# A fused attention and experts block: row loop written out, key squares after the value copy, two pieces of VectorE work moved

## The diff under test

The loop over the first seven rows is a Python loop, so the program has each row's instructions once. In a KV job ScalarE copies the keys to `raw_k`, then the values to `v_hi`, and then squares the keys from `raw_k` in SBUF and no longer from the slot in PSUM; a new semaphore `k_squared` holds VectorE's key variance until the squares are there. On VectorE the first job of step 0 (ST0) comes ahead of the clamp and magnitudes of the last group's outputs. The chain of small operations for the next group's norms starts in step 7, behind SP1, and no longer behind KV2 in step 8, and is dealt out over steps 7 to 11.

```diff
@@ -146,7 +146,7 @@
             n += len(sum(body_jobs(True, prep, proj, True, proj and g == G - 2, False), []))
         return half, n
 
-    with fori(0, B - 1) as b:
+    for b in range(B - 1):
         half, n = rest(b, False)
         engine.body(b + 1, 0, Jobs(half, n), pj=True)
     half, n = rest(B - 1, True)
@@ -484,6 +484,8 @@
         ro_mag = sem("ro_mag")
         ro_sum = sem("ro_sum")
         ro_done = sem("ro_done")
+        raw_k_copied = sem("raw_k_copied")
+        k_squared = sem("k_squared")
         rq_mag = sem("rq_mag")
         rq_sum = sem("rq_sum")
         rq_done = sem("rq_done")
@@ -711,10 +713,13 @@
                     t0, n = KV_TILES[j]
                     r = rows_of(t0)
                     o = w[0:r, 0:n * 2 * D].rearrange("p (t n) -> p t n", n=2 * D)
-                    nc.scalar.activation(raw_k[0:r, t0:t0 + n, :], o[:, :, 0:D], ACT.Copy)
+                    row = self.kv_home(j)[0]
+                    nc.scalar.activation(raw_k[0:r, t0:t0 + n, :], o[:, :, 0:D], ACT.Copy).then_inc(raw_k_copied, 1)
+                    nc.scalar.activation(v_hi[0:r, vp, ST + t0:ST + t0 + n, 0:D], o[:, :, D:2 * D], ACT.Copy).then_inc(kv_evac, 1)
+                    act.wait_ge(raw_k_copied, row * len(KV_TILES) + (j + 1))
                     for t in range(t0, t0 + n):
-                        nc.scalar.activation(square[0:r, t, :], o[:, t - t0, 0:D], ACT.Square, accum_out=k_square[0:r, t:t + 1])
-                    nc.scalar.activation(v_hi[0:r, vp, ST + t0:ST + t0 + n, 0:D], o[:, :, D:2 * D], ACT.Copy).then_inc(kv_evac, 1)
+                        last = nc.scalar.activation(square[0:r, t, :], raw_k[0:r, t, :], ACT.Square, accum_out=k_square[0:r, t:t + 1])
+                    last.then_inc(k_squared, 1)
                 elif kind == "ST":
                     tokens = slice(j * P, (j + 1) * P)
                     for o, n, by in ((0, 2, 0), (3, 2, 1)):
@@ -801,7 +806,7 @@
 
 
         X_STEPS = 2 * (2 + MOMENT_STEPS) + 2 + ST
-        SELF_CHAIN = {8: 7, 9: 5, 10: 2, 11: 99}
+        SELF_CHAIN = {7: 4, 8: 4, 9: 5, 10: 3, 11: 99}
         LATE_CHAIN_STEP = 3
         Q_STEPS = 2
         EARLY_STEPS, LATE_STEPS = 1 + (MOMENT_STEPS - RSQRT_STEPS) + 1 + RSQRT_STEPS, 1 + RSQRT_STEPS
@@ -891,6 +896,7 @@
                         last = nc.vector.bn_stats(stats[:, j * 5 + i, :], raw_self[:, j, c:c + D])
                     if j == ST - 1:
                         last.then_inc(stat_step, 1)
+                        self.chain = self.norm_self()
                 elif kind == "KV":
                     t0, n = KV_TILES[j]
                     r = rows_of(t0)
@@ -898,8 +904,6 @@
                     o = w[0:r, 0:n * 2 * D].rearrange("p (t n) -> p t n", n=2 * D)
                     nc.vector.tensor_tensor(v_lo[0:r, vp, ST + t0:ST + t0 + n, :], o[:, :, D:2 * D],
                                             v_hi[0:r, vp, ST + t0:ST + t0 + n, 0:D], ALU.subtract).then_inc(free, 1)
-                    if j == 2:
-                        self.chain = self.norm_self()
                 elif kind == "ST":
                     dve.wait_ge(selfT_hi_done, self.pr * ST + j + 1)
                     tokens = slice(j * P, (j + 1) * P)
@@ -956,6 +960,7 @@
                     dve.wait_ge(stat_step, base + 1)
                     yield from moments(nc, stats[:], D, mean[:, 0:10], None, [x[:, 0:10] for x in (st_a, st_b, st_c, st_d)],
                                        eps_w[:, 0:10], wait)
+                dve.wait_ge(k_squared, row * len(KV_TILES) + (3, len(KV_TILES))[half])
                 yield wait(self.key_variance(half))
                 for _ in rsqrt(nc, rstd[:, lo:hi], st_d[:, lo:hi], st_c[:, lo:hi], wait):
                     if after_mean:
@@ -1051,10 +1056,15 @@
                         for c in range(CK):
                             self.split_ctx(part, c)
                 for k, names in enumerate(steps):
-                    if k == 0 and attend and ot:
-                        if self.more and g - 1 in MAG_BODIES:
-                            self.dve.wait_ge(rq_done, (b + 1) * ST + (MAG_BODIES.index(g - 1) + 1))
-                        self.round_outputs(self.at - 1)
+                    first_job, names = names[:1], names[1:]
+                    if k == 0:
+                        for name in first_job:
+                            self.job(name, jobs)
+                        first_job = []
+                        if attend and ot:
+                            if self.more and g - 1 in MAG_BODIES:
+                                self.dve.wait_ge(rq_done, (b + 1) * ST + (MAG_BODIES.index(g - 1) + 1))
+                            self.round_outputs(self.at - 1)
                     if attend and k % 2 == 1:
                         self.low(k + 1)
                     if prep and k + 1 == NT:
@@ -1063,7 +1073,7 @@
                         if ot:
                             self.dve.wait_ge(ro_sum, self.at)
                         self.take_outputs(0, g)
-                    for name in names:
+                    for name in first_job + names:
                         self.job(name, jobs)
                     if prep and k == LATE_CHAIN_STEP:
                         for _ in self.norms(self.pr, 1):
```

## The computation

```
ln_out = _ln(hidden_states, ln_w, ln_b)
q = _ln(_fp8_linear_pertensor(ln_out, wq, wq_scale, q_in_scale).reshape(b, s, g, hpg, d), qln_w, qln_b)
k = _ln(_fp8_linear_pertensor(ln_out, wk, ...).reshape(b, s, g, d), kln_w, kln_b)
v = _fp8_linear_pertensor(ln_out, wv, ...).reshape(b, s, g, d)
core = _gqa(q, k, v)                       # self attention
qx = _ln(_fp8_linear_pertensor(ln_out, wqx, ...), qxln_w, qxln_b)
kx, vx = split(einsum('bsi,oi->bso', cond, w_kv_x))
kx = _ln(kx.reshape(b, sc, g, d), kxln_w, kxln_b)
xout = _gqa(qx, kx, vx)                    # attention over the context
catq = _div_clamp_fp8(concatenate([core, xout]), proj_smooth)
x = x + tanh(g_xattn[0]) * einsum('bsi,oi->bso', catq, wproj) * scale
...                                        # then the experts part
```

## Where the time went without the edit

| what | before |
|---|---|
| time, median of 3 runs | 3437.55 us (3430.42 to 3438.91) |
| the profiled execution's own time | 3439.83 us, span 3438.1 us |
| TensorE (PE) matmul busy | 2841.1 us, 83% |
| VectorE (DVE) busy | 2771.0 us, 81% |
| ScalarE (ACT) busy | 2335.0 us, 68% |
| GpSimd (POOL) busy | 1301.4 us, 38% |
| mean granted TensorE clock | 0.974 |
| v_lo of a KV job on VectorE (L899) | x448, mean 401 ns |
| VectorE waiting for ScalarE's v_hi (L717) | 214.6 us in 222 waits |

### Profiler output for the unedited kernel

The page is one execution under the profiler, slowest core; times in us unless marked ns, Lnnn a source line. Parts: engine busy times, 40 slices in busy tenths (PEclk is TensorE's granted clock), DMA queues, the critical chain, the costliest instruction groups (busy, mean ns, idle before and its releaser), DMA issues. The chain is left out here.

```text
span 3438.1 us, 82240 instructions
## 1 busy us (share of the span) xinstructions
PE 2841.1 (83%) x27075; PEld 2080.8 (61%) x27075; DVE 2771.0 (81%) x7489; ACT 2335.0 (68%) x6380; POOL 1301.4 (38%) x1438
## 2 busy tenths in 40 slices
PE   0688888888888888888888888888888888888687
PEld 0466666666666666666666666666666666666354
DVE  6689987888878887888878887888878888886533
ACT  3577776777767776777767776777767777776132
POOL 3134433344433533344433433344433433444211
PEclk9899999999999999999999999999999999999898
DMA  5000001000010001000010001000010000000612
GB/s 210 32 13 15 18 28 37 13 15 28 21 34 10 18 28 37 18 10 28 21 34 15 13 28 37 18 10 28 21 34 18 15 23 24 18 18 20 194 64 80
DMA packets 83405, 115.51 MB, mean 34 GB/s; under 512 B 7329, under 2 KB 67617, under 8 KB 82209
## 3 DMA queue, kind: packets, MB, share of 16 engines
q1 hardware_dynamic: 81440, 105.86, 9.8%
q0 software_dynamic: 1536, 4.20, 0.4%
HBM read 83.54 MB, written 26.49 MB: 32 GB/s over the span
## 5 line engine op out<-in xcount | busy, mean ns | idle before, releaser
L1159 POOL TENSOR_TENSOR p_lo<-p_f,p_hi 128x512 f16<-128x512 f32 x448 | 555.8, 1241 | 1570.9 <-ACT p_hi L770 1569.5
L661 PE MATMUL o_ps<-v_hi,p_hi 128*128 128x129 f16 (+1 forms) x3840 | 711.1, 223 | 75.7 <-DVE p_lo L999 52.3
L663 PE MATMUL o_ps<-v_hi,p_lo 128*128 128x129 f16 (+1 forms) x3840 | 710.5, 222 | 0.0
L662 PE MATMUL o_ps<-v_lo,p_hi 128*128 128x128 f16 (+1 forms) x3840 | 708.6, 221 | 0.0
L769 ACT ACTIVATE p_f<-score 128x512 f32<-128x512 f32 (+1 forms) x960 | 577.2, 601 | 18.6 <-PE score L642 11.1
L770 ACT ACTIVATE p_hi<-score 128x512 f16<-128x512 f32 (+1 forms) x960 | 583.4, 608 | 0.0
L714 ACT ACTIVATE raw_k<-work 128x256 f32<-128x256 f32 (+1 forms) x448 | 165.0, 368 | 582.4 <-PE work L571 582.4
L571 PE MATMUL work<-wkv_hi,ctx_hi 128*128 128x256 f16 (+1 forms) x1664 | 461.7, 277 | 96.7 <-DVE selfT_lo L908 69.8
L921 DVE TENSOR_REDUCE mx<-work 128x1 f32<-128x834 f32 x512 | 509.0, 1014 | 5.2 <-PE work L591 5.1
L999 DVE TENSOR_TENSOR p_lo<-p_f,p_hi 128x512 f16<-128x512 f32 (+1 forms) x512 | 456.7, 892 | 48.3 <-ACT p_hi L770 33.4
L661 PEld LDWEIGHTS o_ps<-v_hi,p_hi 128*128 128x128 f16 (+1 forms) x3840 | 378.9, 99 | 135.5 <-DVE p_lo L999 63.6
(11 more groups left out here) (260 smaller groups left out, 6616.5 us busy)
## 6 DMA issues: line engine op xcount, KB each, us to landing
smooth<-inv_smooth SPq DMA_DIRECT2D x64, 256.0 KB, 3.5
piece<-in_w_experts SPq DMA_DIRECT2D x64, 216.0 KB, 3.1
w_split<-piece_hi SPq DMA_DIRECT2D x64, 108.0 KB, 2.8
w_split<-piece_lo SPq DMA_DIRECT2D x64, 108.0 KB, 3.1
ctx_in<-in_ctxT SPq DMA_DIRECT2D x8, 833.0 KB, 5.1
w_stage<-in_w_self SPq DMA_DIRECT2D x8, 768.0 KB, 7.2
ctx_in<-in_ctxT SPq DMA_DIRECT2D x8, 768.0 KB, 4.4
ew_hi<-w_split SPq DMA_DIRECT2D x1, 6048.0 KB, 25.1
```

Source lines behind the costliest of these rows:

```text
L661: nc.tensor.matmul(o, ph, v_hi[0:r, ap, k, :], start=first and j in (0, 3), stop=False, skip_group_check=True)
L662: nc.tensor.matmul(o[:, 0:D], ph, v_lo[0:r, ap, k, :], start=False, stop=False, skip_group_check=True)
L663: last = nc.tensor.matmul(o, pl, v_hi[0:r, ap, k, :], start=False, stop=final, skip_group_check=True)
L1159: nc.gpsimd.tensor_tensor(p_lo[0:r, m % RING, :], p_f[0:r, m % RING, :], p_hi[0:r, m % RING, :], ALU.subtract).then_inc(plo_pool, 1)
```

## Forecast, written ahead of the run

No engine is full; TensorE's short waits for `work` slots were taken to pace the groups. Half of 191 us, counted as 95, plus 33 for the turns, off 3437.5 gives about 3310 us, range 3235 to 3385.

## Timing with the edit

New time over old: 1.0269, so slower.

The changed kernel takes 3527.65 us (median of 3 runs, 3525.42 to 3530.8), against 3437.55 us before: ratio 1.0269, 95% interval 1.0243 to 1.0294. It is 90 us slower.

The account below looks back on a forecast made before the run.

Parts of the forecast that it names:

- the written out rows: Six loop turns, each costing TensorE about 3 us of issue wait and 2.5 us of clock: 33 us saved.
- the squares last: KV jobs: slot freed 0.96 us earlier, saving 88 us of TensorE waits ahead of MX and 33.4 ahead of SP, before halving.
- ST0 first: Start of a group: releasing ST0 ahead of the magnitudes saves TensorE's waits ahead of KV6, counted as 70 us before halving.
- the magnitudes had slack until step 9: VectorE's output magnitudes come 1.2 us later, with slack until step 9; no cost was added for this.
- the clock for the loop's turn: The 50 us with one turn in them ran at granted clock 0.95, counted as 2.5 us a turn.
- VectorE's new wait for the squares: Step 8, third key tile: up to 0.96 us a group; paid whole, with slots not pacing, 36 us more, 3473 us; slower 0.04.

## Afterwards

### Why the kernel became slower and the prediction was wrong

I had forecast about 3310 us; 3528 were measured, on the other side of the 3437 of the kernel before. The jobs named here each fill a slot of the PSUM tile `work` that VectorE frees: ST0 and ST1 turn a coming group's self attention operand, KV projects keys and values (v_hi, v_lo), SP projects for the self attention, MX takes a maximum of scores, and the key turn and the output turn transpose.

The main cause of the 90 us is the order of VectorE's work, in two places. ST0 ahead of the output magnitudes costs 108 us in the changed kernel (3420.0 us without it) and 100 us alone on the written out kernel (3501 against 3401 us). The chain from step 7 costs 55 us (3472.4 us with its old place). Against them stand the written out rows, 36 us, and the squares last, 34 us. Taken one after the other they lead from 3437 to the changed kernel, 3437 - 36 - 34 + 105 + 55 = 3527; 105 is ST0's price beside the squares last and without the chain's move (3472.4 - 3367.2). That this closes proves nothing, since each term is the difference of two of the runs on that path. What can be tested is whether a part costs the same in different company. ST0 first does: 100, 105 and 108 us. The squares last do not: they give 34 us without the moves, 28 with ST0 first (3500.9 against 3472.4) and 6 with the chain moved too (3533.2 against 3527.7), less than the runs can tell. So the chain's new place cost 32 us with the squares ahead and 55 with them last, in the latter case by taking away most of what the squares give.

**ST0 first was counted as 70 us won.** This is the step that failed. I read TensorE's 69.8 us of waits for selfT_lo ahead of KV as time that an earlier release would save, and that wait did fall, to 22.1 us. But the time was moved to the next job, not saved. VectorE takes its work in a fixed order, and the key turn needs what stands behind ST0, ST1, p_lo and the last key tile's v_lo. Putting ST0 first made that whole stretch longer: with the rows written out, from the end of yo (the last group's outputs, right ahead of their magnitudes) to v_lo it takes 6.18 us in place of 4.94, the average of 62 groups. Two things changed in it:

- VectorE sits idle until ScalarE has copied ST0's high half. This is nearly all of the price in this stretch, 1.13 us a group; in total VectorE waits so 109.2 us in 64 waits in the changed kernel, 9.3 us before. With ST0 first and the squares ahead it was 76.5 us: with the squares last, those of the job before stand on ScalarE ahead of ST0's copy. I took ST0 as ready when VectorE gets to it; the magnitudes had been covering that wait, and 9.3 us of wait in the old order said only that it was covered.
- The magnitudes release GpSimd's q_sum, 2.1 us long. It used to run while VectorE worked on ST0 and ST1; now it runs across p_lo, which takes 1.85 us in place of 0.87. By the Trainium skill, "SBUF — State Buffer", section "SBUF: two separate sides", a VectorE operation with two inputs in SBUF and a GpSimd operation that reads SBUF share a port pair, and whichever starts first has it for its whole instruction. The trace agrees: in both orders p_lo ends 0.55 us after q_sum does. But this point is hardly a net cost: the magnitudes used to run beside GpSimd's p_lo, and freed of it they are 0.88 us a group shorter (their longest step took 1161 ns before, 427 ns after), against 0.98 us more for VectorE's p_lo. VectorE's busy time even fell, from 2780.9 us to 2750.7.

My claim that the magnitudes had slack until step 9 looked at their user alone, and not at what they stand in front of.

**Clock.** About half of ST0's price or more is the clock. Alone it took the mean granted clock from 0.980 to 0.967; full clock missing is 0.020 x 3401 = 68 us and 0.033 x 3503 = 116 us, an estimate of 48 of the 100 us. TensorE's busy time rose by 68 us for the same 27075 matmuls (2822.7 to 2890.9), and its idle time by only 33, because most of the new wait ahead of the key turn (87.1 us) is made up for by shorter waits elsewhere, 83.9 to 22.2 us ahead of KV above all. The score matmuls behind the longer wait ran at the lower level, 0.63 us in place of 0.38. I had priced the clock for the loop's turn, but not for new waits.

**The chain's new place was not priced at all.** In step 7 its first seven small operations stand ahead of MX1's maximum, which frees the slot of the output turn. VectorE in the changed kernel:

```profile
1364.24 0.84 DVE L178 TENSOR_TENSOR st_a<-stats 128x10 f32<-128x10 f32 x1
1365.01 0.16 DVE L179 TENSOR_TENSOR st_b<-stats 128x10 f32<-128x10 f32 x1
...
1365.77 0.17 DVE L184 TENSOR_TENSOR st_d<-st_d,eps_w 128x10 f32<-128x10 f32 x1
1365.98 1.03 DVE L925 TENSOR_REDUCE mx<-work 128x1 f32<-128x834 f32 x1
```

and TensorE there:

```profile
1367.06 0.62 PE L610 MATMUL work<-identb,ro 128*128 128x128 bf16 x8 [0.96 <-DVE mx L925]
```

The maximum starts 1.74 us after the chain began. 0.84 us of it is the first operation, 166 ns in the median before and 846 ns now (306 and 825 ns on average); GpSimd's p_lo ran from 1363.90 to 1365.05 beside it. TensorE waits 92.4 us in 61 waits ahead of the output turn; with the chain alone put back it waits 5.8 us there, and the kernel takes 55 us less.

**The squares last were counted as 121 us, 60 after halving, and gave 34.** The direction was right, but by luck as to where. With the rows written out, moving the squares hardly changed the waits that I had counted on: 101.7 to 93.0 us ahead of MX and 29.5 to 31.6 ahead of SP. The gain came through ST0's release, 83.9 to 49.8 us ahead of KV, and through p_lo, 52.2 to 40.0. VectorE's v_lo of the last step, ahead of yo, the magnitudes and ST0, had waited for ScalarE and now waits less, so all that stands behind it is earlier. First the squares ahead, then last:

```profile
1248.12 0.42 DVE L899 TENSOR_TENSOR v_lo<-work,v_hi 128x256 f16<-128x256 f32 x1 [0.89 <-ACT v_hi L717]
...
1234.35 0.42 DVE L904 TENSOR_TENSOR v_lo<-work,v_hi 128x256 f16<-128x256 f32 x1 [0.32 <-ACT v_hi L718]
```

That is 0.57 us in this group, and TensorE's 64 waits ahead of KV are 0.53 us shorter each, 34 us, as much as the kernel won. Ahead of MX it is VectorE and not ScalarE that sets the time. In step 12, rows written out and squares last, ScalarE ends v_hi at 1270.6 us, but VectorE is still in the chain; it writes v_lo at 1271.15 and TensorE waits 1.30 us, where it waited 1.37 us with the squares ahead. VectorE there, both moves undone:

```profile
1269.65 1.14 DVE L166 SCALAR_TENSOR_TENSOR rstd<-st_c,rstd 128x16 f32<-128x16 f32 x1
...
1271.08 0.15 DVE L991 SCALAR_TENSOR_TENSOR norm_bias<-mean,rstd 128x1 f32<-128x1 f32 x1
1271.15 0.41 DVE L904 TENSOR_TENSOR v_lo<-work,v_hi 128x256 f16<-128x256 f32 x1
```

The first of these lines is a small operation that takes 0.17 us at its other places in this chain; here it runs beside GpSimd's p_lo, from 1269.61 to 1270.76. The trace had put TensorE's wait down to v_lo; I moved what comes ahead of v_lo on ScalarE, without asking whether VectorE was free 0.96 us earlier. VectorE's new wait for the squares, which I had priced at 36 us and as the way to a slower kernel, did not appear: in the changed kernel VectorE's idle time ahead of the key variance is 0.0 us in 128 of them, and with the squares last and both moves undone the kernel is faster.

**The written out rows were right.** 33 us were counted, 36 measured with nothing else changed. The 14.7 us of issue wait are gone (18 were counted), and the mean granted clock rose from 0.974 to 0.980, an estimate of 0.026 x 3438 - 0.020 x 3401 = 21 us (15 were counted). By the Trainium skill, "Runtime: NRT & Kernel Launch", section "Instruction fetch mechanics", a taken branch beyond the two fetched pages stalls until its target has been fetched. The trace agrees in that the turns had about 3 us of issue wait before and have none after; that the engine was fetching in that time, no run shows.

What stays open: no run moved ST0 without moving the start of q_sum, so that VectorE's idle time is the cause and the p_lo collision hardly one is read from the balance of the trace and not from a run. GpSimd's work moved against other operations too: the second key variance of a group (128 x 7 values) took 800 ns with ST0 first and 242 ns without, and what that is worth was not tested. Nor was the division between the clock and the waits, nor why the chain's new place takes away the gain of the squares.

### What to carry to other kernels

A wait on a slot names the last release, not the time that can be won. Before moving work on an in-order engine, list what the moved piece waits for, what it stands in front of, and which other engine it sets going and beside what that will then run; a small wait in the old order may mean that something covers it. Price a bundle of changes part by part, and a part also beside the others, since one can take another's gain: here two parts won 70 us by themselves and two lost 160, and with the losing two undone the kernel is 2.0% faster than before instead of 2.7% slower.

### What the runs showed of the hardware

- A wait of TensorE of 1.57 us in a busy stretch, with one of 0.43 us behind it, was followed by 3.4 us at a granted clock of 0.50, the 1.2 GHz level (score matmuls 0.63 for 0.38 us); a wait of 1.28 us in another run was not. In the run with 56 waits of about 1.6 us (87.1 us together) the mean granted clock was 0.013 lower than without them, and the trace's clock record has 50 stretches at the lower level in place of 20, so not every such wait lowered it.
- A VectorE operation on 128 x 10 values took 166 ns in the median in one place and 846 ns in another, with GpSimd's subtraction beside it; VectorE's 1024-wide 16 bit step took 1161 ns on average with GpSimd's work beside it and 427 ns without, and its p_lo 1.85 us in place of 0.87: the length of an operation can be set by another engine.
- ScalarE's square of 128 x 128 values with its accumulator read took 482 ns from PSUM and 509 ns from SBUF (832 of each).
